# Two GNN layers on one core: the node groups run from the highest down, and all message scatters go behind the last table store

**Profile.** One profiled execution on the slowest core, in us unless ns is written; L12 is line 12 of the kernel. 1 busy time (PEld: TensorE's weight loads), 2 busy tenths in 40 slices (PEclk: granted clock), 3 DMA queues, 4 the chain that ended last, 5 costly groups with the idle time before them and its releaser, 6 DMA issues.

```text
span 1490.6 us, 24949 instructions
## 1 busy us (share of the span) xinstructions
PE 1100.7 (74%) x6919; PEld 866.0 (58%) x6919; DVE 1027.0 (69%) x4303; ACT 796.3 (53%) x1834; POOL 1017.4 (68%) x819
## 2 busy tenths in 40 slices
PE   0500399999994788898986377666668587899997
PEld 0300377777773676676776256555556465577775
DVE  1220199999982566676675498777878287899997
ACT  0300167666673465665664144444434176788997
POOL 6777587877877678778777668777787555445401
PEclk9965699999997899999998698888888799999999
DMA  6999777777767687878878534344342488999996
GB/s 271 413 416 418 291 155 158 153 153 155 152 144 126 174 215 185 212 198 212 213 186 179 116 101 103 99 109 105 101 105 70 113 214 229 267 301 302 307 291 201
DMA packets 216253, 295.09 MB, mean 198 GB/s; under 512 B 24678, under 2 KB 140948, under 8 KB 212532
## 3 DMA queue, kind: packets, MB, share of 16 engines
q1 hardware_dynamic: 155924, 234.03, 47.0%
q0 software_dynamic: 60192, 59.46, 24.5%
HBM read 136.46 MB, written 156.94 MB: 197 GB/s over the span
## 4 chain that ended last, share of the span: by engine, by line
POOL 34%; issue 19%; DMA 16%; PE 14%; DVE 9%; SPq 7%; ACT 1%; POOLq 0%; ACTq 0%; DVEq 0%
POOL sums_a_a L563 13%; POOL sums_a L572 7%; SPq L349 6%; POOL x_dst L547 5%; POOL table_y L616 4%; PE bY L1200 4%; DMA sums_a_a<-U,to_a 4%; POOL a_dst L539 4%; DMA sums_a<-x_src,dst_i 4%; PE bU L1222 4%; DMA xt<-in_x 3%; POOL x_src L531 2%; DVE st L855 2%; DMA x_dst<-sums_a_a,src_i 2%; PE bH L1186 2%
## 5 line engine op out<-in xcount | busy, mean ns | idle before, releaser
L563 POOL DMA_INDIRECT sums_a_a<-U,to_a x198 | 328.3, 1658 | 104.5 <-issue 52.1
L659 ACT ACTIVATE yd<-yd,nm,rs 128x128 f32<-128x128 f32 (+1 forms) x684 | 281.8, 481 | 0.0
L572 POOL DMA_INDIRECT sums_a<-x_src,dst_i x99 | 159.1, 1607 | 131.2 <-DMA sums_a<-x_src,dst_i 108.7
L1200 PE MATMUL bY<-wos,x1T 128*128 128x128 f32 (+1 forms) x782 | 156.7, 283 | 17.2 <-DVE yd L846 17.2
L855 DVE BATCH_NORM_STATS2 st<-yd 128x6 f32<-128x128 f32 (+1 forms) x782 | 167.9, 277 | 0.1
L1222 PEld LDWEIGHTS bU<-V,S 128*128 128x128 f32 x1188 | 145.1, 199 | 25.8 <-ACT V L710 20.6
L1200 PEld LDWEIGHTS bY<-wos,x1T 128*128 128x128 f32 (+1 forms) x782 | 127.8, 199 | 52.4 <-issue 52.4
L1222 PE MATMUL bU<-V,S 128*128 128x128 f32 x1188 | 151.0, 283 | 9.3 <-ACT V L710 8.4
L1200 PE MATMUL bY<-wos,x2T 128*128 128x128 f32 (+1 forms) x782 | 156.0, 282 | 0.0
L547 POOL DMA_INDIRECT x_dst<-sums_a_a,src_i x99 | 120.8, 1221 | 31.9 <-issue 27.7
L846 DVE TENSOR_TENSOR yd<-bY,xt 128x512 f32<-128x512 f32 x147 | 100.4, 683 | 52.9 <-PE bY L1200 44.0
(11 more groups left out here) (124 smaller groups left out, 2571.0 us busy)
## 6 DMA issues: line engine op xcount, KB each, us to landing
sums_a_a<-x_src SPq DMA_DIRECT2D x28, 1848.0 KB, 51.2
xt<-in_x SPq DMA_DIRECT2D x97, 256.0 KB, 2.9
table_y<-yd SPq DMA_DIRECT2D x97, 256.0 KB, 2.4
xt<-table_y SPq DMA_DIRECT2D x97, 256.0 KB, 4.1
x_dst<-sums_a SPq DMA_DIRECT2D x97, 256.0 KB, 4.0
out<-yd SPq DMA_DIRECT2D x97, 256.0 KB, 3.9
sums_a<-zeros SPq DMA_DIRECT2D x29, 768.0 KB, 6.3
rb<-src_as_float SPq DMA_DIRECT2D x66, 192.0 KB, 4.3
```

The costliest lines, as they stand in the source:

```text
L563: pool.indirect_dma_start(out=C_units, out_offset=rows_of(index, W * s.k + c), in_=UU[s.slot][:, c, :], in_offset=None, compute_op=ALU.add ...
L572: pool.indirect_dma_start(out=A2, out_offset=rows_of(to_a2, W * s.k + c), in_=x_src[:, W * s.k + c, :], in_offset=None, compute_op=ALU.add ...
L659: ins = nc.scalar.activation(y[0:p, q, :], y[0:p, q, :], ACT.Identity, scale=rs[g.slot][0:p, q:q + 1], bias=nm[g.slot][0:p, q:q + 1])
L1200: ins = mm(bY[0:p, q * D:(q + 1) * D], t[:, q * p:(q + 1) * p], wo_sb[:, h, :], start=(h == 0), stop=(h == 1))
```

**Timings so far.**

| | before |
|---|---|
| median of 3 runs | 1491.34 us (1488.11 to 1499.3) |
| the profiled execution, own time / span | 1492.37 us / 1490.6 us |
| busy: PE / DVE / ACT / POOL | 74% / 69% / 53% / 68% |
| L572 message scatters, x99 | busy 159.1 us, idle before them 131.2 us, of that 108.7 behind their own DMAs |
| L563 scatters, x198 | busy 328.3 us |
| chain that ended last | POOL 34%, issue 19%, DMA 16%, PE 14%, DVE 9% |

**Task.**

```python
src = randint(E, 0, N); dst = sort(minimum(int(N * uniform(E) ** 2.0), N - 1))

# layer 0: two rounds of mean aggregation over row = src, col = dst, and self loops
x1 = relu(mean_agg(x)  @ W1 + b1)
x2 = relu(mean_agg(x1) @ W2 + b2)
y  = layernorm(x + concat([x1, x2]) @ Wout + bout)

# layer 1: one message for each edge, summed by dst
agg = segment_sum(relu(y[src] + edge_attr), dst)
h   = relu(((1 + eps) * y + agg) @ V1 + c1)
out = layernorm(y + h @ V2 + c2)
```

**Change tried.** The dense stage and the last stage take the node groups from the highest rows to the lowest (`FULL - g.k`), so that the short group is now step 0; `is_any(ND - 1)` and `is_any(NG - 1)` become `is_any(0)` in `dims`, the loads and the stores. The messages are added from edge group 32 down to 0, none of them among the `put_y`, and `need_row` is computed for this order. HELPED stays at 84.

```diff
-    EARLY_A2 = 8
     HELPED = 84
@@ dims
-            return (LP, LJ) if g.is_any(NG - 1) else (P, 4)
+            return (LP, LJ) if g.is_any(0) else (P, 4)
@@ load_x (store_y, load_y and store_out likewise)
-                if g.is_any(ND - 1):
+                if g.is_any(0):
                     sp.dma_start(xt[g.slot][0:LP, 0:LJ, :], x_last).then_inc(xt_in[g.slot], 16)
                 else:
-                    sp.dma_start(xt[g.slot][:, :, :], x4[g.k]).then_inc(xt_in[g.slot], 16)
+                    sp.dma_start(xt[g.slot][:, :, :], x4[FULL - g.k]).then_inc(xt_in[g.slot], 16)
@@ load_a2
                 needed = sp.value_load(need_row[0:1, g.k:g.k + 1], min_val=16 * W, max_val=16 * T)
                 sp.wait_ge(a2_added, needed)
-                if g.is_any(NG - 1):
+                if g.is_any(0):
...
-                    sp.dma_start(four[g.slot][:, :, :], a24[g.k]).then_inc(xt_in[g.slot], 16)
+                    sp.dma_start(four[g.slot][:, :, :], a24[FULL - g.k]).then_inc(xt_in[g.slot], 16)
@@ the bounds for need_row
-            nc.gpsimd.iota(bounds_i[:, :], [[4 * P, P]], base=4 * P, channel_multiplier=0).then_inc(bounds_ok, 1)
-            nc.gpsimd.iota(weight_i[:, :], [[0, 1]], base=16 * W, channel_multiplier=16 * W).then_inc(bounds_ok, 1)
+            nc.gpsimd.iota(bounds_i[:, :], [[-4 * P, P]], base=4 * P * FULL, channel_multiplier=0).then_inc(bounds_ok, 1)
+            nc.gpsimd.iota(weight_i[:, :], [[0, 1]], base=16 * W * G, channel_multiplier=-16 * W).then_inc(bounds_ok, 1)
...
-            v.tensor_reduce(out=least[:, :], in_=dst_groups[:, :], axis=mybir.AxisListType.X, op=ALU.min).then_inc(dLeast, 1)
+            v.tensor_reduce(out=most[:, :], in_=dst_groups[:, :], axis=mybir.AxisListType.X, op=ALU.max).then_inc(dMost, 1)
...
-            v.tensor_scalar(reached[:, :], bounds_f[:, :], least[:, 0:1], weight[:, 0:1], ALU.is_gt,
+            v.tensor_scalar(reached[:, :], bounds_f[:, :], most[:, 0:1], weight[:, 0:1], ALU.is_le,
                             ALU.mult).then_inc(dReach, 1)
@@ add_messages
-                if s.k:
-                    pool.wait_ge(a2_added, 16 * W * s.k)
+                if s.k < G - 1:
+                    pool.wait_ge(a2_added, 16 * W * (G - 1 - s.k))
@@ the third edge phase on POOL
                 put_y(edge(k))
-                if k and k % (G // EARLY_A2) == 0:
-                    add_messages(edge(k // (G // EARLY_A2) - 1))
-            for k in range((G - 1) // (G // EARLY_A2), G):
+            for k in reversed(range(G)):
                 add_messages(edge(k))
```

More of the change, by code:

```diff
@@ L225, in gnn @@
         weight_i, weight = sb("weight_i", [G, 1], I32), sb("weight", [G, 1])
-        least, need_f, need_i = sb("least", [G, 1]), sb("need_f", [P, 1]), sb("need_i", [P, 1], I32)
+        most, need_f, need_i = sb("most", [G, 1]), sb("need_f", [P, 1]), sb("need_i", [P, 1], I32)
         need_row = bounds_i[0:1, :]
@@ L240, in gnn @@
         xs_got = sems("xs_got")
-        a2_added, need_out, need_in, groups_in_sb, bounds_ok, dLeast, dReach, pReach, dNeed, dBound = (sem(n) for n in (
-            "a2_added", "need_out", "need_in", "groups_in_sb", "bounds_ok", "dLeast", "dReach", "pReach", "dNeed", "dBound"))
+        a2_added, need_out, need_in, groups_in_sb, bounds_ok, dMost, dReach, pReach, dNeed, dBound = (sem(n) for n in (
+            "a2_added", "need_out", "need_in", "groups_in_sb", "bounds_ok", "dMost", "dReach", "pReach", "dNeed", "dBound"))
         dC, dCe, pC2, dC2, oNd = (sem(n) for n in ("dC", "dCe", "pC2", "dC2", "oNd"))
@@ L326, in load_x @@
             def load_x(g):
-                if g.is_any(ND - 1):
+                if g.is_any(0):
                     sp.dma_start(xt[g.slot][0:LP, 0:LJ, :], x_last).then_inc(xt_in[g.slot], 16)
                 else:
-                    sp.dma_start(xt[g.slot][:, :, :], x4[g.k]).then_inc(xt_in[g.slot], 16)
+                    sp.dma_start(xt[g.slot][:, :, :], x4[FULL - g.k]).then_inc(xt_in[g.slot], 16)
             def store_y(g):
                 wait(sp, dC, g.k + 1)
-                if g.is_any(ND - 1):
+                if g.is_any(0):
                     sp.dma_start(y_last, yd[g.slot][0:LP, 0:LJ, :]).then_inc(y_out[g.slot], 16)
                 else:
-                    sp.dma_start(y4[g.k], yd[g.slot][:, :, :]).then_inc(y_out[g.slot], 16)
+                    sp.dma_start(y4[FULL - g.k], yd[g.slot][:, :, :]).then_inc(y_out[g.slot], 16)
             def next_x(g):
@@ L452, in load_y @@
             def load_y(g):
-                if g.is_any(NG - 1):
+                if g.is_any(0):
                     sp.dma_start(xt[g.slot][0:LP, 0:LJ, :], y_last).then_inc(xt_in[g.slot], 16)
                 else:
-                    sp.dma_start(xt[g.slot][:, :, :], y4[g.k]).then_inc(xt_in[g.slot], 16)
+                    sp.dma_start(xt[g.slot][:, :, :], y4[FULL - g.k]).then_inc(xt_in[g.slot], 16)
             def load_a2(g):
@@ L472, in store_out @@
                     sp.wait_ge(oNp, g.k - HELPED + 1)
-                if g.is_any(NG - 1):
+                if g.is_any(0):
                     sp.dma_start(out_last, yd[g.slot][0:LP, 0:LJ, :]).then_inc(y_out[g.slot], 16)
                 else:
-                    sp.dma_start(out4[g.k], yd[g.slot][:, :, :]).then_inc(y_out[g.slot], 16)
+                    sp.dma_start(out4[FULL - g.k], yd[g.slot][:, :, :]).then_inc(y_out[g.slot], 16)
             for k in range(RO - 1):
@@ L997, in _ @@
             dve.wait_ge(groups_in_sb, 16)
-            v.tensor_reduce(out=least[:, :], in_=dst_groups[:, :], axis=mybir.AxisListType.X, op=ALU.min).then_inc(dLeast, 1)
-            dve.wait_ge(dLeast, 1)
+            v.tensor_reduce(out=most[:, :], in_=dst_groups[:, :], axis=mybir.AxisListType.X, op=ALU.max).then_inc(dMost, 1)
+            dve.wait_ge(dMost, 1)
             dve.wait_ge(dBound, 1)
-            v.tensor_scalar(reached[:, :], bounds_f[:, :], least[:, 0:1], weight[:, 0:1], ALU.is_gt,
+            v.tensor_scalar(reached[:, :], bounds_f[:, :], most[:, 0:1], weight[:, 0:1], ALU.is_le,
                             ALU.mult).then_inc(dReach, 1)
```

**Forecast.** The message chain with its tail, not TensorE, sets the end: last put 1140 + 246 + 78 = 1464, last message issued near 1460, plus 35 for POOL's scaling and groups 90 to 97, gives 1495 us, range 1474 to 1516.

**After the run.** The kernel needs nearly the same time, 0.42% less.

Over 20 runs each, the changed kernel takes 1491.72 us (1479.15 to 1497.29) and the kernel before 1498.65 us (1488.11 to 1504.54): a ratio of 0.9958, 95% interval 0.9939 to 0.9978. That is faster by 0.42%, some 6 us. The profiled execution has a span of 1487.1 us; before it was 1490.6.

What follows compares the result with a forecast made beforehand.

Steps and rivals of the forecast that it cites:

- The third edge phase is bound by POOL, and taking the messages out saves 31 us: Third edge phase: POOL never idles; removing seven message groups saves 31 us, last put ends near 1140 instead of 1171.
- The chain of 33 message groups takes 320 us up to its last scatter: Messages behind the last put: 24 groups at 10.25 us, nine at 8.7, from 1140 to 1464; last issued near 1460.
- The node groups meet the messages near group 85: Last stage, new order: node groups run freely at some 2.6 us each and wait for messages only near group 85.
- POOL's scaling holds the store of group 84, and the stores hold the loads: End of last stage: scaling from group 84 waits behind all messages until 1460, its stores block loads; 35 us follow.
- The 31 us are given back, so the time is a little longer: Whole span: the 31 us won in the third edge phase are lost at the end, 1460 + 35 = 1495 us.
- The strongest way to a slower end, a falling clock and a slow refill: 1512 us: Last stage: TensorE's clock falls in the long block, last groups refill slower, messages at 9.5 us to the end: 1512 us.

**Why the prediction was wrong in its direction, and which of its steps held.**

The forecast was 1495 us, a little slower than the 1491.34 us known then. Over 20 runs each, the changed kernel took 1491.72 us and the kernel before 1498.65: faster by 0.42% (ratio 0.9958, interval 0.9939 to 0.9978).

The main cause of the outcome: the change lets the last put end 21.2 us earlier and feeds the node groups from the first one on, but it hangs the end on a serial chain of 33 message groups (298 us from 1152.2 to 1450.4), and behind that chain on POOL's scaling of node groups 84 to 97. With that scaling given to VectorE the ratio to the kernel before fell from 0.9958 to 0.9882. So of the 1.2% that the same change wins with VectorE scaling, 0.42% remained; the other 0.8% (an estimate: 0.3 to 1.3% by the two intervals) was lost to a constant that the change left alone, the node group from which POOL does the scaling (HELPED, 84).

- *The third edge phase is bound by POOL, and taking the messages out saves 31 us.* The mechanism was right, the size was not: the last put ended 21.2 us earlier. An iteration fell from 9.88 to 8.99 us (28 of them, 863.39 to 1140.08 and 867.76 to 1119.57), which is 24.9 us. The 40.9 us taken for four iterations with messages was the second longest of six such stretches, whose mean is 40.3, and the gain was counted seven times; the seventh message group stood where POOL was waiting for VectorE's last results anyway (from 1140.08 and 1119.57 to the first scatter of the last put it was 27.5 us before and 26.8 after), so that POOL did not set the pace to the end of the phase, as the forecast had it. The phase also began 4.4 us later in this profile. In the three profiles with the old order it began at 863 to 867 us and in the five with the new one at 868 to 875; no run here tells why, or whether that is more than scatter.
- *The chain of 33 message groups takes 320 us up to its last scatter (24 groups at 10.25 us and nine at 8.7, less 4 for the landing).* This is the step that failed, and it was large enough to turn the direction by itself: the chain took 298 us, 22 less. With 320 us and the other terms as measured the sum is 1152.2 + 320 + 36.7 = 1509, slower than before. The pace of each stretch was taken too slow. The first four groups, while the node groups were only starting, took 7.5 us each (1152.22 to 1182.24). Under full load a group took 9.83 us (21 of them from 1201.01 to 1407.44), where the old last stage had 10.25. And while the node groups stood still a group took 7.2 us (four groups from 1416.42 to 1445.17), where 8.7 was taken from a stretch of the kernel before in which node groups were running. The forecast had itself said that the queue of loads would stop before the chain ended; that this stop speeds up the rest of the chain was not put into the sum. (The forecast also says that 25 groups went behind the last put before the change; it was 26, which its sum does not use.)
- The Trainium skill, "DMA: Bandwidth & Descriptors", section "Anatomy of one DMA — SWDGE (gpsimd) path", puts about 2.0 us of fixed cost on each DMA, most of it the confirmation that the write has landed, and its section "Latency and other measured facts" says that a lighter load on HBM makes it smaller. The trace agrees in kind: POOL's idle time ahead of a message group was 1.9 us while it was alone (1445.17) and 4.9 at the end of the full load (1407.44).
- *The node groups meet the messages near group 85.* In the changed kernel they did not: no load waited over 5 us for a message, and what stopped them after the load of group 91 was the store of group 84, waiting for POOL. With all the scaling given to VectorE they met the messages at group 94, nine groups later than forecast: its load went out at 1423.45 us, 6 us behind the one before it, and the last at 1459.93.
- *POOL's scaling holds the store of group 84, and the stores hold the loads.* This held: 36.2 us of wait at that store, and from the end of the last message scatter to the end of the span 36.7 us where the prediction had 35. With 70 instead of 84 node groups ahead of the border the wait was 69.3 us, that last part 74.1 us, and the kernel slower than the one before by 1.6% (interval 0.7 to 2.4%). With three message groups fewer the wait was 20.4 us and the last part 35.8.
- The same page of the Trainium skill, section "Anatomy of one DMA — SWDGE (gpsimd) path", says that a wait for a semaphore "happens on the issuing sequencer before dispatch", not in the DMA engines. The trace agrees: between 1414.45 and 1451.02 us the queue of SyncE issued nothing, neither the store nor a load behind it. That the loads could have gone out is shown by the run in which VectorE does all the scaling: there five of those six loads of message sums went out by 1438.0 us, and only the last, which needs every message group, had to wait until 1459.9.
- *The 31 us are given back, so the time is a little longer.* The forecast was 1460 + 35 = 1495; the span was 1450.4 + 36.7 = 1487.1. The forecast moved up by 4 us from three runs whose median lay 7 us under that of 20, and the kernel was in fact faster by 6; against the median of the 20 the same 1495 us would have meant a little faster. The sum had the right form, and that it came within 8 us of the span is in part luck, for two of its errors are larger and point opposite ways. The chain was forecast 22 us too long and its start 12 us too early (1140 against 1152.2, 10 us of it the smaller saving: the last put ended at 1149.9, and POOL then waited 2.3 us for the last message sums), which put the last scatter 10 us too late; the tail was 2 us too short. A sum of stages with an error of 8 us can't tell slower by 0.25% from faster by 0.42%.
- *The strongest way to a slower end, a falling clock and a slow refill: 1512 us.* The granted clock did fall after PE had run out of work, to 0.50 (the lower of its two levels, 1.2 and 2.4 GHz) in the stretch from 1455 to 1460 us, but it was at 0.99 from 1460 to 1465. Only the first interval of the refill shows it: POOL's scalings are 3.65 us apart there (1458.42 to 1462.07) and 2.63 after it, as they were before the change. The messages ran at 9.83 us a group under full load and at 7.2 while the node groups stood still, and not at 9.5 to the end.

What each part is worth: the messages moved behind the last put, with the old order of nodes, made the kernel slower by 1.2% (ratio 1.0122). The reversed order on top of that made it faster by 1.6%, for with `dst` crowded towards the low nodes the first node groups then need few messages: the loads' waits for messages fell from 103.5 us to 18.8 (and 4.9 at the first load). The reversed order alone, with eight message groups left in the third phase, was not run. That more was to be had than 0.42% is shown by VectorE's scaling (0.9882), while the same edit in the kernel before made no difference that can be told (0.9972, interval 0.993 to 1.0015); there the queue had waited 4.6 us in all for POOL's scaling.

**What to carry to other kernels.**

When an in-order engine gets more work ahead of a small task that others wait for, look up that task and ask what hangs on it: here 0.45 us of scaling for each node group stopped a queue for 36 us, through a store that stood ahead of the loads. A constant that splits work between engines (HELPED) is tuned to one order of the program and has to be set again with it. And when a change moves a serial chain into or out of the company of heavy traffic, take its pace from rows with that same company: a message group took from 7.2 to 10.25 us here, and the wrong choice among them was 22 us in the sum.

**What the runs showed of the hardware.**

The pace of dependent scatters went with the load of the DMA engines: a group of three took 7.2 us at a DMA share of 0.31 and 9.8 at 1.03, with the same 1.55 us for each on POOL. What differed was the wait for the landing, 1.9 us against 3.7 to 6.0. TensorE, after 34.5 us without a matmul, came back at a granted clock of 0.50 and was at 0.99 within one or two node groups. The pause itself was 34.5 us; the clock cost about 1 us, an estimate from the one long interval between scalings (3.65 against 2.63 us). Granted clock in three stretches of the changed kernel (columns as above: the last three are the clock, the DMA share and GB/s):

```profile
1420.00:1450.00 30.00, 2.17 (x14) 1.34 (x12) 0.82 (x7) 2.96 (x7) 19.76 (x14) 0.60 0.31 28
1455.00:1460.00 5.00, 3.30 (x16) 3.30 (x17) 3.17 (x13) 1.51 (x5) 0.45 (x1) 0.50 0.99 320
1460.00:1465.00 5.00, 5.00 (x34) 3.94 (x34) 4.64 (x24) 4.21 (x11) 0.75 (x2) 0.99 1.00 340
```
